# Moving row normalisation, a bias and running counts between engines in a graph-attention stage

### What does this kernel compute?

```python
x = x + gnn(layernorm(x), adj)              # attention masked by adj, softmax, elu
n = layernorm(x)                            # rows for the experts
gate_logits = n @ gate_w + gate_b           # 16 experts
topk_vals, topk_idx = top_k(gate_logits, 2)
h = relu(n @ w1[e] + b1[e])                 # for the two experts e of each node
expert_out = h @ w2[e] + b2[e]
x = x + layernorm(n + moe) * gamma + beta   # moe: the two, weighted by softmax(topk_vals)
```

### What does the change do?

ScalarE normalises two of the four row tiles (`rows_late`) with a shift that VectorE prepares (`row_shift`); the last two graphs keep all four tiles on VectorE. ScalarE's `features` and VectorE's `feature_shift` stand earlier in the turn. TensorE adds the gate bias to the logits in PSUM, and the left-over counts `over` to the rank counts, which it also sums in fewer, wider products. VectorE reads logits and counts directly in PSUM. The split of the second biases moves from turn 9 to turn 0.

```diff
-        SPLIT_AT = 9
+        SPLIT_AT = 0
@@ gpsimd, rstds
                 if o == 0:
                     wait_for(pool, s_feat, n - 1)
+                else:
+                    wait_for(pool, s_x2n_late, min(n - 1, G - 2))
@@ scalar
+            def rows_late(g):
+
+                act.wait_ge(s_rshift, g + 1)
+                bin_wait(act, g - RB)
+                for i in range(TPG - LATE_ROWS, TPG):
+                    n = i - TPG + LATE_ROWS
+                    last = nc.scalar.activation(row_out[:, g % RB, 0, i, 0:D], x_sb[:, g * TPG + i, :], ACT.Identity,
+                                                bias=row_shift_of[:, n:n + 1], scale=rstd[:, TPG + i:TPG + i + 1])
+                last.then_inc(s_x2n_late, 1)
@@ scalar, body
                     relu(k, 3)
+                if has(k, -2) and k != -1:
+                    features(k + 2)
                 if has(k, 0):
                     exps(k, 3)
                 if has(k, -1):
                     queries_copy(k + 1, 1 - b)
                 if has(k, 0):
                     exps(k, 2)
-                if has(k, -2) and k != -1:
-                    features(k + 2)
+                if has(k, 2) and k < G:
+                    rows_late(k - 2)
@@ tensor, ranks
-                for a in range(TPG + 1):
-                    o = bank[7][:, E * (a + 1):E * (a + 2)]
-                    for c in range(a):
-                        last = mm(o, ones_bf[:, :], member[:, c, :], start=(c == 0), stop=(a == TPG and c == a - 1))
-                    if a < TPG:
-                        last = mm(o, before_bf[:, :], member[:, a, :], start=(a == 0), stop=True)
+                mm(bank[7][:, E:E + (TPG + 1) * E], ident_bf[:, :],
+                   over[:, g, :].rearrange("p (a e) -> p a e", a=1).to_broadcast((P, TPG + 1, E)), start=True, stop=False)
+                counts(before_bf, 0, 0, TPG)
+                for a in range(1, TPG + 1):
+                    last = counts(ones_bf, 0, a, TPG + 1 - a, stop=(a == TPG))
@@ tensor, rows_transposes
                 pe.wait_ge(s_x2n, g + 1)
+                pe.wait_ge(s_x2n_late, min(g + 1, G - 2))
@@ tensor, logits
+                mm(bank[7][:, E:E + TPG * E], ones[0:1, :],
+                   gate_bias[0:1, :].rearrange("p (a e) -> p a e", a=1).to_broadcast((1, TPG, E)), start=True, stop=False)
@@ vector
+            def row_shift(g):
+
+                dve.wait_ge(s_rs2, g + 1)
+                wait_for(dve, s_x2n_late, g)
+                V.scalar_tensor_tensor(out=row_shift_of[:, :],
...
@@ vector, rows
-                for i in range(TPG):
+                for i in range(TPG - LATE_ROWS if g < G - 2 else TPG):
@@ vector, body
                 if has(k, 1):
                     inverse_sums(k - 1)
+                if has(k, -2):
+                    feature_shift(k + 2)
                 if has(k, 0):
                     scores(k, 2)
                     scores(k, 3)
-                if has(k, -2):
-                    feature_shift(k + 2)
                 if has(k, -1):
                     mask(k + 1)
+                if has(k, 2) and k < G:
+                    row_shift(k - 2)
                 if has(k, 3):
                     slot(k - 3)
@@ vector, gate
-                s.did(V.tensor_tensor(logit[:, :, :], bank[7][:, E:E + TPG * E].rearrange("p (a e) -> p a e", a=TPG),
-                                      gate_bias[:, :].rearrange("p (a e) -> p a e", a=1).to_broadcast((P, TPG, E)), ALU.add))
-                s.wait()
+                logit = bank[7][:, E:E + TPG * E].rearrange("p (a e) -> p a e", a=TPG)
@@ vector, slot
-                V.scalar_tensor_tensor(out=grown_up[:, :], in0=over[:, g, :], scalar=float(P - 1), in1=counted,
-                                       op0=ALU.add, op1=ALU.add)
-                V.tensor_tensor(over_new[:, :], over[:, g, :], counted, ALU.add)
-                s.did(V.tensor_tensor(from_new[:, :, :], bank[7][:, E:(TPG + 1) * E].rearrange("p (a e) -> p a e", a=TPG),
-                                      each(over[:, g, :]), ALU.add))
+                from_new = bank[7][:, E:(TPG + 1) * E].rearrange("p (a e) -> p a e", a=TPG)
+                V.tensor_scalar(grown_up[:, :], counted, float(P - 1), None, ALU.add)
```

More of the change, by code:

```diff
@@ L58, in graph_attention_and_routed_experts @@
     PARTS = 3
+    LATE_ROWS = 2
     bins = [nc.dram_tensor(f"expert_bins_{u}", (sum(PLACES[:u + 1]) * P, ROW), F32, kind="Internal").ap()
@@ L136, in graph_attention_and_routed_experts @@
         feat_shift = sb("feat_shift", [P, TPG])
+        row_shift_of = sb("row_shift", [P, LATE_ROWS])
         row_out = sb("row_out", [P, RB, K, TPG, ROW])
@@ L139, in graph_attention_and_routed_experts @@
         x2T = sb("x2T", [P, N])
-        logit = sb("logit", [P, TPG, E])
         top = sb("top", [P, TPG, 8])
@@ L144, in graph_attention_and_routed_experts @@
         member = sb("member", [P, TPG, E], BF16)
-        over = sb("over", [P, G + 1, E])
+        over = sb("over", [P, G + 1, E], BF16)
         tail_end = sb("tail_end", [P, G + 1, E])
@@ L148, in graph_attention_and_routed_experts @@
         zeros = sb("zeros", [P, E])
-        over_new = sb("over_new", [P, E])
         grown_up = sb("grown_up", [P, E], I32)
@@ L154, in graph_attention_and_routed_experts @@
         new_end = sb("new_end", [P, E])
-        from_new = sb("from_new", [P, TPG, E])
         place = sb("place", [P, TPG, E])
@@ L215, in graph_attention_and_routed_experts @@
         s_place = sem("places_made")
+        s_rshift, s_x2n_late = sem("row_shift_made"), sem("late_rows_made")
         s_gap, s_gtanh = sem("gap_made"), sem("gate_tanh_made")
@@ L426, in graph_attention_and_routed_experts @@
         LATE = 5
-        SPLIT_AT = 9
+        SPLIT_AT = 0
         CUTS = 5
-        GATE_STEPS, SLOT_STEPS = 3, 6
+        GATE_STEPS, SLOT_STEPS = 2, 6
         def bin_wait(eng, g):
@@ L465, in _ @@
             load_x(2)
+            sp.dma_start(b2_rows[:, :], b2).then_inc(s_b2, 16)
             sp.wait_ge(s_blank, 1)
@@ L483, in _ @@
                                  w2.rearrange("e (c p) d -> p (e c) d", p=P)).then_inc(s_late, 16)
-                if g == 4:
-                    sp.dma_start(b2_rows[:, :], b2).then_inc(s_b2, 16)
                 if g == 6:
@@ L708, in rows_out @@
                 act.wait_ge(s_x2n, g + 1)
+                act.wait_ge(s_x2n_late, min(g + 1, G - 2))
                 nc.scalar.copy(row_out[:, g % RB, 1, :, 0:D], row_out[:, g % RB, 0, :, 0:D]).then_inc(s_row_out, 1)
+            def rows_late(g):
[6 more added lines that the diff above has]
+                last.then_inc(s_x2n_late, 1)
             def features(g):
@@ L885, in ranks, with counts @@
                 pe.wait_ge(s_member, g + 1)
-                for a in range(TPG + 1):
-                    o = bank[7][:, E * (a + 1):E * (a + 2)]
-                    for c in range(a):
-                        last = mm(o, ones_bf[:, :], member[:, c, :], start=(c == 0), stop=(a == TPG and c == a - 1))
-                    if a < TPG:
-                        last = mm(o, before_bf[:, :], member[:, a, :], start=(a == 0), stop=True)
+                def counts(weights, c, a, n, start=False, stop=False):
+                    return mm(bank[7][:, E * (a + 1):E * (a + 1 + n)], weights[:, :],
+                              member[:, c:c + n, :].rearrange("p a e -> p (a e)"), start=start, stop=stop)
+                mm(bank[7][:, E:E + (TPG + 1) * E], ident_bf[:, :],
[3 more added lines that the diff above has]
+                    last = counts(ones_bf, 0, a, TPG + 1 - a, stop=(a == TPG))
                 last.then_inc(s_rank, 1)
@@ L916, in logits @@
                     pe.wait_ge(s_gate_w, 16 * 2)
+                mm(bank[7][:, E:E + TPG * E], ones[0:1, :],
+                   gate_bias[0:1, :].rearrange("p (a e) -> p a e", a=1).to_broadcast((1, TPG, E)), start=True, stop=False)
                 for c in range(TPG):
                     last = mm(bank[7][:, E * (c + 1):E * (c + 2)], x2T[:, c * P:(c + 1) * P], gate_sb[:, :],
-                              start=True, stop=True)
+                              start=False, stop=(c == TPG - 1))
                 last.then_inc(s_logit, 1)
@@ L1130, in feature_shift @@
                                        in1=rstd[:, 0:TPG], op0=ALU.mult, op1=ALU.mult).then_inc(s_fshift, 1)
+            def row_shift(g):
+                dve.wait_ge(s_rs2, g + 1)
+                wait_for(dve, s_x2n_late, g)
+                V.scalar_tensor_tensor(out=row_shift_of[:, :],
+                                       in0=mv[:, 2 * TPG - LATE_ROWS:2 * TPG, 0:1].rearrange("p a b -> p (a b)"),
+                                       scalar=-1.0, in1=rstd[:, 2 * TPG - LATE_ROWS:2 * TPG], op0=ALU.mult,
+                                       op1=ALU.mult).then_inc(s_rshift, 1)
             def rows(g):
@@ L1191, in body @@
                     return
-                if k == SPLIT_AT:
-                    bias_cut()
                 if has(k, 0):
```

(23 more changed lines are left out.)

### Where does the old version spend its time?

One profiled execution on the slowest core, in us unless ns is written; L12 is line 12 of the kernel. 1 busy time (PEld: TensorE's weight loads), 2 busy tenths in 40 slices (PEclk: granted clock), 3 DMA queues, 4 the chain that ended last, 5 costly groups with the idle time before them and its releaser, 6 DMA issues.

```text
span 569.9 us, 11551 instructions
## 1 busy us (share of the span) xinstructions
PE 460.5 (81%) x3197; PEld 384.9 (68%) x3197; DVE 410.7 (72%) x1800; ACT 319.7 (56%) x859; POOL 327.1 (57%) x336
## 2 busy tenths in 40 slices
PE   4799999999989998978985996968959689988500
PEld 3367776776667776757874985948949588878400
DVE  5246788888888889778893682757866669966585
ACT  3488888778787788676560652515433345443200
POOL 2212256776677767646676376875667550565573
PEclk9999999999999999999997898869969799969855
DMA  7434858744646363551033353535655544643342
GB/s 231 163 105 166 242 191 266 211 131 136 165 138 192 122 205 112 181 136 39 30 99 89 94 149 84 145 89 131 159 134 134 135 122 134 174 124 103 89 121 64
DMA packets 82275, 78.84 MB, mean 138 GB/s; under 512 B 7795, under 2 KB 67619, under 8 KB 80934
## 3 DMA queue, kind: packets, MB, share of 16 engines
q1 hardware_dynamic: 73446, 60.99, 37.2%
q0 software_dynamic: 8192, 16.86, 10.2%
q10 hardware_dynamic: 576, 0.26, 0.2%
HBM read 44.44 MB, written 33.65 MB: 137 GB/s over the span
## 4 chain that ended last, share of the span: by engine, by line
PE 48%; DVE 18%; issue 13%; ACT 12%; another core or an unknown queue 3%; POOL 2%; DMA 1%; ACTq 1%; DVEq 1%; POOLq 0%; SPq 0%
PE bank L1018 13%; PE bank L1003 12%; PE bank L861 4%; PE bank L901 3%; PE bank L871 3%; DVE no_edge L1073 2%; PE bank L990 2%; POOL yy L634 2%; ACT relu L671 2%; PE bank L918 2%; PE bank L879 2%; DVE row_out L1137 2%; ACT prob L675 2%; PE bank L1016 2%
## 5 line engine op out<-in xcount | busy, mean ns | idle before, releaser
L634 POOL DMA_INDIRECT yy<-expert_results,slots x128 | 138.5, 1082 | 90.1 <-DVE y L1368 42.0
L581 POOL DMA_INDIRECT expert_bins<-row_out,slots x128 | 140.5, 1098 | 54.1 <-issue 40.5
L785 ACT ACTIVATE hidT<-bank,b_cols 128x128 f32<-128x128 f32 x316 | 87.8, 380 | 134.1 <-remote 86.5
L1018 PE MATMUL bank<-w_sb,hidT 128*128 x632 | 106.9, 306 | 19.9 <-issue 19.8
L1018 PEld LDWEIGHTS bank<-w_sb,hidT 128*128 128x128 f32 x632 | 92.9, 206 | 23.3 <-issue 20.6
L1003 PE MATMUL bank<-xgT,w_cur 128*128 128x128 f32 x632 | 93.1, 299 | 16.8 <-issue 14.8
L1368 DVE SCALAR_TENSOR_TENSOR y<-bank,xg 128x128 f32<-128x128 f32 x158 | 47.3, 343 | 75.2 <-remote 48.9
L1003 PEld LDWEIGHTS bank<-xgT,w_cur 128*128 128x128 f32 x632 | 85.2, 211 | 22.2 <-issue 22.1
L879 PEld LDWEIGHTS bank<-vh,probT 128*128 128x128 f32 x512 | 63.2, 192 | 15.2 <-issue 13.7
L871 PE MATMUL bank<-featT,qT 128*128 128x512 f32 x128 | 67.1, 606 | 0.0
L1095 DVE CUSTOM_DVE_ANT_0 prob<-bank,relu 128x512 f32<-128x512 f32 x64 | 43.4, 681 | 32.4 <-ACT relu L671 32.3
(11 more groups left out here) (143 smaller groups left out, 742.2 us busy)
## 6 DMA issues: line engine op xcount, KB each, us to landing
adj_sb<-in_adj_dram SPq DMA_DIRECT2D x16, 1024.0 KB
expert_bins<-xg SPq DMA_DIRECT2D x10, 1032.0 KB, 8.4
expert_results<-y SPq DMA_DIRECT2D x78, 128.0 KB
xg<-expert_bins SPq DMA_DIRECT2D x38, 258.0 KB
x_sb<-in_x_dram SPq DMA_DIRECT2D x16, 256.0 KB
out_dram<-x_sb SPq DMA_DIRECT2D x15, 256.0 KB
expert_bins<-row_out,slots POOLq DMA_INDIRECT x128
w_all<-in_L_ffn_w_dram SPq DMA_DIRECT2D x1, 2048.0 KB, 13.8
```

The lines of the kernel that those rows point to most:

```text
L581: nc.gpsimd.indirect_dma_start(bins[u], bass.IndirectOffsetOnAxis(ap=slots[:, g, i, j:j + 1], axis=0), row_out[:, r, j, i, :], None).then_ ...
L634: nc.gpsimd.indirect_dma_start(yy[:, b, i, j * D:(j + 1) * D], None, results[0:rows, :], bass.IndirectOffsetOnAxis(ap=slots[:, g, i, j:j + 1],
L785: r = nc.scalar.activation(hidT[:, t % NB, c * P:(c + 1) * P], hidden_of(t, c), ACT.Relu, bias=b1_cols[:, bass.ds(e * FC + c, 1)])
L1018: m2 = mm(out_psum(t), hidT[:, t % NB, c * P:(c + 1) * P], w2_sb[:, bass.ds((e * FC + c) * D, D)], start=False, stop=(c == FC - 1))
```

### How fast was the old version?

| What | Value |
|---|---|
| Median of 3 runs | 572.74 us (564.31 to 576.58) |
| Profiled execution | 571.65 us, span 569.9 us |
| TensorE busy, 150 to 200 us | 44.90 of 50 us |
| VectorE busy, 150 to 200 us | 43.26 of 50 us |
| ScalarE busy, 150 to 200 us | 39.43 of 50 us |
| GpSimd busy, 150 to 200 us | 34.69 of 50 us |
| Granted TensorE clock, 150 to 200 us | 1.00 of full speed |
| The five operations that split the second biases (one turn, VectorE, on the chain) | 1.26 us, from 154.08 to 155.34 us |

### What was expected?

One loop through four engines was taken to bound the graph stage: +0.2 us a turn, about +3 us, or -4 us with qT in time; the bias split at most -1.3 us. Taking -2 us gave 571 us, range 560 to 579 us.

### Did it help?

Slower: a run takes 2.4% more time than it did.

| | Median | Ratio to before, 95% interval | First to last mask |
|---|---|---|---|
| Kernel before | 568.36 us (10 runs) | | 237.3 us |
| Kernel after | 580.65 us (10 runs) | 1.0242 [1.0201, 1.0282] | 250.0 us |

The account below looks back on a forecast made before the run.

Parts of the forecast that it names:

- The sum of a turn: Graph-stage loop over four engines: -0.5 + 0.2 + 0.5 = +0.2 us a turn, about +3 us over 14 turns.
- with qT in time: Case in the graph stage that qT does not delay the first score: -0.3 us a turn, about -4 us.
- The sign without the late signal: Direction of the graph-stage turn sum: a loss of +0.2 us a turn, about +3 us over 14 turns.
- The row wait: TensorE's wait for row_out in each graph turn: work taken from VectorE can end it, gaining at most 0.52 us.
- The bias product: TensorE's added product for the gate bias: put at 0.2 us a turn, as its neighbours take 0.10 us each.
- qT half a microsecond later: ScalarE's earlier features delay qT some 0.5 us, and TensorE's first score waits for it: +0.5 us a turn.
- The strongest way to a slower kernel: Late qT and ScalarE's added row tiles both land on the loop: 0.9 us a turn, 585 us.
- The split of the biases: The split of the second biases leaves a full graph turn, gaining at most 1.3 us.
- The expert stage: The stage of more than 250 us was claimed to be untouched by the change.

### Why was the prediction wrong?

The main cause: in the changed kernel TensorE's signal that the gate logits are done reaches VectorE 2.7 us late in each turn from the fourth gate on, while GpSimd issues its run of row scatters: the signal is held, and let go together with the next ones. VectorE, to which the change had left less work, stands still 3.1 us for it, and a turn takes 17.3 us in place of about 16. That is shown: with two scatters per turn moved behind the probability transposes and GpSimd's next rstd put ahead of them, the signal came 0.01 us behind its record, a turn took 14.9 us, and the changed kernel fell from 579.4 to 551.5 us. Without any scatter, and without that exchange, the turn was 14.9 us as well.

- **The sum of a turn, +0.2 us, is the step that failed.** It took TensorE's signals to come when its records end, and followed one loop through TensorE, ScalarE and the mask. The loop that ended last runs from the rows over TensorE's logits to VectorE's gate and back, and 2.7 us of it is a late signal that the sum had no term for. Measured were +12.7 us between the first and the last mask, where about +3 us or, with qT in time, -4 us had been summed.
- **The sign without the late signal was wrong too.** With the scatters moved in both kernels, the change saves 232.4 - 226.3 = 6.1 us of graph stage and 7.4 us of the whole, where +3 us had been summed for the turns. From 80 to 260 us TensorE then waits 5.5 us for the rows and 4.5 us for the mask without the change, and 1.0 and 0.7 us with it.
- **The row wait** of 0.52 us on TensorE was to go: it went, the row transposes start without a wait.
- **The bias product** was put at 0.2 us and took 0.36 us (180.49 to 180.85). Taken out again, it left the signal as late.
- **qT half a microsecond later** was right as an event: qT ends at 174.75 + 0.67 = 175.42 us, the mask at 174.85, and the first score starts at 175.51. As a cost of 0.5 us it was wrong: the wait ahead of that score was 0.61 us before and 0.68 us after, and the changed kernel with moved scatters keeps ScalarE's new order, and TensorE is busy 49.74 of 50 us.
- **The strongest way to a slower kernel**, qT and the added rows both on the loop, gave 585 us, near the 580.65 us measured, by another cause. The kernel before with only the bias product added had late logits without that order.
- **The split of the biases**, at most -1.3 us, was not isolated. In the kernel before, the turn with the split took 17.1 us and its neighbours 15.7 and 15.8 us, which is a difference near that bound.
- **The expert stage** was to stay untouched. The part behind the last mask took 321.3 us before and 313.9 us after in the two profiled executions, and 315.3 us in a second one of the changed kernel, so no loss lies there; whether the difference is more than spread between executions was not tested.

A sign of it stood in the trace of the kernel before, in the transposes of TensorE and the copies of ScalarE that read them:

```profile
190.05 1.07 PE L861 MATMUL bank<-ident,prob 128*128 128x128 f32 x8
```
```profile
192.53 1.08 ACT L666 COPY probT<-bank 128x512 f32<-128x512 f32 x2 [2.18 <-PE bank L861]
```

The copies started after 2.18 us of idle time, though all eight transposes were recorded as ended at 190.05 + 1.07 = 191.12 us, and the first four, which the first copy reads, at 190.68. Their signal came at 192.51, 1.8 us late. That was the same hold, on a signal that cost little there: the move of the scatters was worth 5 us of graph stage to that kernel and 24 us to the changed one.

Not settled is why the logits' signal escapes the hold in the kernel before and not after. Their recorded ends lie 1.4 and 1.5 us ahead of the end of the last scatter's issue, almost the same. Before, they also lie about 0.1 us ahead of the end of the scatter in progress, and after, 0.2 us; but with the gate bias back on VectorE two signals with 0.05 and 0.09 us were held. Taking the bias product out did not free the signal, and adding it alone to the kernel before gave late signals, on a chip where that kernel was not profiled.

### What carries over to other kernels?

Compare each consumer's start with the recorded end of what it waits for: where a start is a microsecond or more behind and the engine was free, the signal may be late, whether or not the view names a releaser, and work saved elsewhere cannot pass it. Look then at what another engine issues at that time, and move that before judging a change: here an ordering of two indirect transfers decided whether the same change cost 12 us or saved 7 us. In a loop that several engines close, price every way around it, and not only the one that the last profile shows as longest.

### What did the hardware show that was not expected?

- Signals of TensorE were held for up to 3.5 us while GpSimd issued a run of indirect scatters, and let go 1.0 to 1.5 us behind the last one in nearly all steady turns of five traces (0.2 to 1.4 us in the kernel before). Without scatters none of the logits' or following transposes' signals was late by more than 0.02 us. Not every scatter does it: in the turn shown, five were issued from 174.10 to 180.88 us while TensorE's signals came on time, and only the last two fell together with late ones. VectorE's signals were not held with them: in the kernel before, that of `mv`, recorded at 190.80 us, released GpSimd at 190.83, while TensorE's of 190.68 came at 192.51. What in the chip holds them was not tested.
- GpSimd's rstd took 2.03 us beside VectorE's mask (172.86 us in the kernel after, and 2.03 to 2.04 us in nine such turns) and 1.04 us in most other places.
